# Start and end of a two-layer graph attention kernel written out in an order of their own for each engine

### What is the reference?

```python
# x (128, 128, 384), adj (128, 128, 128): 128 graphs of 128 nodes; 12 heads of 32
def layer0(x, adj, Wq, Wk, Wv, bv, Wo, bo):
    q, k, v = x @ Wq.T, x @ Wk.T, x @ Wv.T + bv            # split into 12 heads
    scores = einsum('bqhd,bkhd->bhqk', q, k) * 384 ** -0.5 + (adj + adj)
    p = softmax(scores)                                     # rows of zeros give 0
    return einsum('bhqk,bkhd->bqhd', p, v) @ Wo.T + bo

def layer1(x, adj, Wq, bq, Wk, bk, Wv, bv, beta):
    q, k, v = x @ Wq + bq, x @ Wk + bk, x @ Wv + bv         # split into 12 heads
    scores = einsum('bhqd,bhkd->bhqk', q, k) / sqrt(32) + beta * adj
    scores = where(adj > 0, scores, -9e15)
    return einsum('bhqk,bhkd->bhqd', softmax(scores), v)

x = layernorm(x + layer0(x, adj, ...))
return layernorm(x + layer1(x, adj, ...))
```

### What was edited?

Bodies -2 to 2 and bodies 62 to 68 are no longer made from the common body: each engine has a function `first` and a function `last` with the same calls written out one after the other, each engine's in an order of its own. Bodies 3 to 7 and the loop keep their code. The splitting of the weights moves in among the calls of `first`. Nothing is computed that wasn't before, and nothing is left out; buffers and PSUM banks are the same. On ACT and DVE the splitting of Wq, Wk and Wv of layer 0 stood ahead of the first transposed x; now x comes first. Splitting the layer 1 weights stood in one block on ACT (ahead of body 0) and on POOL (behind body 0); now it is spread. PE's `first` has all six q and k products of pair 0 and its first scores ahead of the products for v. The diff, cut:

```diff
--- before.py
+++ after.py
@@ -40,7 +40,7 @@
 
 
 
-FIRST, LAST = -2, PAIRS + 4
+BODY_FROM = 3
 LOOP_FROM = 8
 LOOP_N = PAIRS - 2 - LOOP_FROM
 assert LOOP_N % 2 == 0
@@ -97,16 +97,16 @@
     return isinstance(r, int) and r + off == n
 
 
-def iterations(eng, body, after_loop=None):
-    for n in range(FIRST, LOOP_FROM):
+def iterations(eng, first, body, last, after_loop=None):
+    first()
+    for n in range(BODY_FROM, LOOP_FROM):
         body(0, n)
     with eng.bass.Fori(0, LOOP_N // 2, engines=bass.OrderedEngineSet([eng.engine]), hint_back_edge=True) as turn:
         for u in range(2):
             body(2 * turn, LOOP_FROM + u)
     if after_loop:
         after_loop()
-    for n in range(LOOP_FROM + LOOP_N, LAST + 1):
-        body(LOOP_N, n - LOOP_N)
+    last()
 
...
                 spread_probs(1, m4, 1)
-                if not is_peeled(r, off, -1):
-                    load_adj0(p1)
+                load_adj0(p1)
                 spread_probs(0, m1, 1)
                 load_adj1(m2)
                 store(m5, 1)
                 spread_probs(1, m3, 0)
                 spread_probs(0, n, 0)
-                if not is_peeled(r, off, -2):
-                    load_x(p2)
+                load_x(p2)
                 store(m4, 0)
 
-            iterations(sp, body)
+            def first():
+                q0, q1, q2, q3, q4 = (Pair(0, k) for k in range(5))
+                load_adj1(q0)
+                load_adj0(q1)
+                load_x(q1)
+                spread_probs(0, q0, 0)
+                load_adj0(q2)
+                load_x(q2)
+                spread_probs(0, q0, 1)
+                load_x(q3)
+                spread_probs(0, q1, 0)
+                spread_probs(0, q1, 1)
+                load_x(q4)
+                spread_probs(0, q2, 0)
+                load_adj0(q3)
+
+            def last():
+                z0, z1, z2, z3, z4, z5, z6 = (Pair(LOOP_N, PAIRS - 1 - k - LOOP_N) for k in range(7))
+                spread_probs(1, z5, 1)
+                spread_probs(0, z2, 1)
+                load_adj1(z3)
+                spread_probs(1, z4, 0)
...
+                store(z5, 1)
...
+                spread_probs(1, z2, 0)
...
+                spread_probs(1, z0, 0)
...
+                store(z0, 0)
+                store(z0, 1)
+
+            iterations(sp, first, body, last)
...
-            iterations(pe, body, after_loop)
+            def first():
+                q0, q1, q2, q3, q4 = (Pair(0, k) for k in range(5))
+                transpose_x(q0, 0, 0)
+                transpose_x(q0, 1, 0)
+                project_qk(0, q0, 0, 0)
+                project_qk(0, q0, 1, 0)
+                project_qk(0, q0, 2, 0)
+                project_qk(0, q0, 3, 0)
+                project_qk(0, q0, 4, 0)
+                project_qk(0, q0, 5, 0)
+                scores(0, q0, 0, 0)
+                project_v(0, q0, 0, 0)
+                project_v(0, q0, 1, 0)
+                transpose_x(q1, 0, 0)
+                transpose_x(q1, 1, 0)
+                scores(0, q0, 1, 0)
+                project_qk(0, q1, 0, 0)
+                project_v(0, q1, 0, 0)
+                project_qk(0, q1, 1, 0)
+                project_qk(0, q1, 2, 0)
+                project_qk(0, q1, 3, 0)
+                project_qk(0, q1, 4, 0)
+                project_v(0, q1, 1, 0)
+                transpose_x(q2, 0, 0)
+                transpose_x(q2, 1, 0)
+                attend(0, q0, 0, 0)
+                project_qk(0, q1, 5, 0)
+                scores(0, q1, 0, 0)
+                project_qk(0, q2, 0, 0)
+                project_qk(0, q2, 1, 0)
+                scores(0, q1, 1, 0)
+                project_out0(q0, 0, 0)
+                attend(0, q0, 1, 0)
...
+                project_qk(0, q3, 3, 0)
+                project_qk(1, q0, 5, 0)
+                project_v(1, q0, 0, 0)
+                project_v(1, q0, 1, 0)
+                project_qk(0, q3, 4, 0)
...
+                project_qk(0, q3, 5, 0)
+
+            def last():
+                z0, z1, z2, z3, z4, z5 = (Pair(LOOP_N, PAIRS - 1 - k - LOOP_N) for k in range(6))
+                scores(0, z1, 0, LOOP_N)
+                transpose_x(z0, 1, LOOP_N)
+                project_qk(1, z3, 0, LOOP_N)
+                project_qk(1, z3, 1, LOOP_N)
+                transpose_out1(z5, 0, LOOP_N)
+                project_qk(1, z3, 2, LOOP_N)
...
+                scores(0, z1, 1, LOOP_N)
+                project_qk(0, z0, 4, LOOP_N)
...
+                project_qk(0, z0, 5, LOOP_N)
+                attend(1, z4, 0, LOOP_N)
...
+                project_qk(1, z2, 5, LOOP_N)
+                scores(0, z0, 1, LOOP_N)
+                project_v(1, z2, 0, LOOP_N)
+                project_out0(z1, 1, LOOP_N)
+                scores(1, z2, 0, LOOP_N)
+                transpose_out1(z4, 1, LOOP_N)
...
+                scores(1, z1, 0, LOOP_N)
+                project_out0(z0, 1, LOOP_N)
+                project_v(1, z1, 0, LOOP_N)
+                attend(1, z2, 0, LOOP_N)
+                transpose_x1(z0, 0, LOOP_N)
+                project_v(1, z1, 1, LOOP_N)
+                transpose_out1(z2, 0, LOOP_N)
...
+                transpose_out1(z2, 1, LOOP_N)
+                attend(1, z1, 0, LOOP_N)
+                scores(1, z0, 0, LOOP_N)
+                transpose_out1(z1, 0, LOOP_N)
+                scores(1, z0, 1, LOOP_N)
+                attend(1, z1, 1, LOOP_N)
+                transpose_out1(z1, 1, LOOP_N)
+                attend(1, z0, 0, LOOP_N)
+                project_v(1, z0, 1, LOOP_N)
+                transpose_out1(z0, 0, LOOP_N)
+                attend(1, z0, 1, LOOP_N)
+                transpose_out1(z0, 1, LOOP_N)
+
+            iterations(pe, first, body, last, after_loop)
...
-                if is_peeled(r, off, -1):
-                    high_weights(WO0)
                 qk_out(1, m2, 0, r)
                 exps(1, m3, 0, 4, 6)
...
-                if is_peeled(r, off, -1):
-                    high_weights(WQ1, WK1, WV1)
-
-            high_weights(WQ0, WK0, WV0)
-
-            iterations(act, body)
+
+            def first():
+                q0, q1, q2, q3, q4 = (Pair(0, k) for k in range(5))
+                high_xT(q0, 0)
+                high_xT(q0, 1)
+                high_weights(WQ0)
+                high_weights(WK0)
+                qk_out(0, q0, 0, 0)
+                high_weights(WV0)
+                qk_out(0, q0, 1, 0)
+                qk_out(0, q0, 2, 0)
+                qk_out(0, q0, 3, 0)
+                qk_out(0, q0, 4, 0)
+                qk_out(0, q0, 5, 0)
+                exps(0, q0, 0, 0, 4)
+                high_weights(WO0)
+                exps(0, q0, 0, 4, 12)
+                high_weights(WQ1)
+                high_xT(q1, 0)
+                high_xT(q1, 1)
+                qk_out(0, q1, 0, 0)
...
+                exps(0, q0, 1, 10, 12)
+                high_xT(q2, 0)
+                high_weights(WK1)
+                qk_out(0, q1, 5, 0)
...
+                exps(0, q1, 0, 8, 10)
+                high_o0T(q0, 1)
...
+                qk_out(0, q3, 5, 0)
+
+            def last():
+                z0, z1, z2, z3, z4, z5, z6 = (Pair(LOOP_N, PAIRS - 1 - k - LOOP_N) for k in range(7))
+                exps(1, z4, 0, 2, 6)
+                high_xT(z0, 1)
...
+                high_o0T(z0, 1)
+                exps(1, z2, 1, 6, 8)
+                norm_apply0(z0, 0)
+                exps(1, z2, 1, 8, 12)
+                values_out1(z1, 0)
...
+                qk_out(1, z0, 4, LOOP_N)
+                exps(1, z1, 1, 6, 12)
+                norm_apply1(z2, 0)
+                qk_out(1, z0, 5, LOOP_N)
+                values_out1(z0, 0)
+                out1T_out(z1, 0)
+                exps(1, z0, 0, 0, 12)
+                norm_apply1(z2, 1)
+                out1T_out(z1, 1)
+                exps(1, z0, 1, 0, 12)
+                norm_apply1(z1, 0)
+                out1T_out(z0, 0)
+                values_out1(z0, 1)
+                norm_apply1(z1, 1)
+                out1T_out(z0, 1)
+                norm_apply1(z0, 0)
+                norm_apply1(z0, 1)
+
+            iterations(act, first, body, last)
...
-                if is_peeled(r, off, -1):
-                    low_weights(WO0)
                 flip_probs(0, m1, 1)
                 attention_out1(m4, 0)
                 negate(0, n, 0, (0, 1, 2, 3))
...
-            low_weights(WQ0, WK0, WV0)
-
-            iterations(dve, body)
+            def first():
+                q0, q1, q2, q3, q4 = (Pair(0, k) for k in range(5))
+                low_xT(q0, 0)
+                low_xT(q0, 1)
+                low_weights(WQ0)
+                low_weights(WK0)
+                low_weights(WV0)
+                negate(0, q0, 0, (0, 1, 2, 3))
+                values_out0(q0, 0)
+                abs_max(q0, 0)
+                inverse_sums0(q0, 0)
+                values_out0(q0, 1)
+                low_xT(q1, 0)
+                low_xT(q1, 1)
+                flip_probs(0, q0, 0)
```

(309 more changed lines are left out.)

228 lines of the change are left out of this document (added).

### What did one profiled run look like?

One profiled execution on the slowest core, in us unless ns is written; L12 is line 12 of the kernel. 1 busy time (PEld: TensorE's weight loads), 2 busy tenths in 40 slices (PEclk: granted clock), 3 DMA queues, 4 the chain that ended last, 5 costly groups with the idle time before them and its releaser, 6 DMA issues.

```text
span 2123.8 us, 86803 instructions
## 1 busy us (share of the span) xinstructions
PE 2046.2 (96%) x23808; PEld 1923.4 (91%) x23808; DVE 1814.6 (85%) x8324; ACT 1888.1 (89%) x7816; POOL 1643.1 (77%) x2187
## 2 busy tenths in 40 slices
PE   5799999999999999999999999999999999999984
PEld 5799999999999999999999999999999999999973
DVE  3578888888988988888988988988989888888875
ACT  4489999999999999999999999999999999999975
POOL 2667877888877878878878888888888888787774
PEclk9899999999999999999999999999999999999997
DMA  4245555555555555555555555555555555555554
GB/s 134 58 101 136 135 130 136 132 128 135 132 136 127 133 139 124 136 135 128 138 134 130 137 133 130 141 131 126 139 132 129 134 132 136 127 132 139 118 122 107
DMA packets 225439, 274.19 MB, mean 129 GB/s; under 512 B 25681, under 2 KB 225361, under 8 KB 225361
## 3 DMA queue, kind: packets, MB, share of 16 engines
q1 hardware_dynamic: 225360, 273.26, 53.5%
HBM read 46.67 MB, written 25.17 MB: 34 GB/s over the span
## 4 chain that ended last, share of the span: by engine, by line
PE 87%; POOL 4%; issue 3%; DMA 3%; SPq 2%; DVE 1%; ACT 0%; POOLq 0%; DVEq 0%
PE r_bank L356 22%; PE r_bank L357 21%; PE r_bank L358 21%; PE s_bank L407 10%; PE r_bank L423 8%; DMA prob0T<-flip 2%; PE r_bank L339 2%; PE r_bank L349 2%; PE r_bank L435 2%; SPq L291 1%; POOL prob L924 1%; POOL flip L897 1%; DVE flip L711 1%; POOL w_lo L845 0%; DMA stage<-in_L_gnn_Wv_dram 0%
## 5 line engine op out<-in xcount | busy, mean ns | idle before, releaser
L586 ACT ACTIVATE prob<-neg_s,heads 128x128 f32<-128x128 f32 x3072 | 1191.1, 394 | 18.7 <-DVE flip L711 11.1
L586 ACT ACTIVATION_READ_ACCUMULATOR prob<-neg_s,heads 128x1 f32 x3072 | 594.2, 193 | 0.0
L924 POOL TENSOR_TENSOR prob<-prob,heads 128x512 f32<-128x512 f32 x384 | 389.2, 1042 | 98.7 <-DVE heads L783 98.7
L897 POOL TENSOR_TENSOR flip<-neg_s 128x768 f32<-128x768 f32 x128 | 235.8, 1842 | 186.6 <-DMA prob0T<-flip 171.3
L356 PE MATMUL r_bank<-xT_hi,w_hi 128*128 128x256 f32 x1152 | 357.9, 311 | 14.6 <-DVE xT_lo L717 13.6
L695 DVE CUSTOM_DVE_ANT_0 neg_s<-s_bank,bias 128x128 f32<-128x128 f32 x1536 | 333.5, 286 | 20.6 <-PE s_bank L407 18.9
L695 DVE CUSTOM_DVE_ANT_0 neg_s<-s_bank,adj 128x128 f32<-128x128 f32 x1536 | 333.8, 286 | 2.3 <-PE s_bank L407 1.6
L356 PE MATMUL r_bank<-x1T_hi,w_hi 128*128 128x256 f32 x1152 | 330.8, 287 | 3.8 <-DVE x1T_lo L717 3.8
L358 PE MATMUL r_bank<-xT_hi,w_lo 128*128 128x256 f32 x1152 | 327.9, 285 | 0.0
L357 PE MATMUL r_bank<-xT_lo,w_hi 128*128 128x256 f32 x1152 | 327.9, 285 | 0.0
L357 PE MATMUL r_bank<-x1T_lo,w_hi 128*128 128x256 f32 x1152 | 325.0, 282 | 0.0
(11 more groups left out here) (85 smaller groups left out, 5493.6 us busy)
## 6 DMA issues: line engine op xcount, KB each, us to landing
prob0T<-flip SPq DMA_DIRECT2D x512, 192.0 KB, 3.6
prob1T<-stage SPq DMA_DIRECT2D x512, 192.0 KB, 3.6
x_in<-in_x_dram SPq DMA_DIRECT2D x128, 192.0 KB, 3.3
out_dram<-y SPq DMA_DIRECT2D x128, 192.0 KB, 2.3
adj<-in_adj_dram SPq DMA_DIRECT2D x256, 64.0 KB, 2.7
prob<-in_L_gnn_Wq_dram SPq DMA_DIRECT2D x1, 576.0 KB, 5.6
prob0T<-in_L_gnn_Wk_dram SPq DMA_DIRECT2D x1, 576.0 KB, 6.5
stage<-in_L_gnn_Wv_dram SPq DMA_DIRECT2D x1, 576.0 KB, 7.6
```

Source lines behind the costliest of these rows:

```text
L586: act.activation(prob[layer][:, h, :], neg_s[layer][:, h, :], ACT.Exp, bias=neg_max[layer][:, h:h + 1], scale=-1.0, accum_out=row_sum[laye ...
L897: pool.tensor_tensor(fold_a, neg_s[0][:, :, 0:N // 2], neg_s[0][:, :, N // 2:N], ALU.add).then_inc(fold_steps, 1)
L924: pool.tensor_tensor(prob[0][:, hs, :], prob[0][:, hs, :], inv_sum0[:, hs].unsqueeze(2).to_broadcast([P, HC, N]), ALU.mult).then_inc(probn ...
```

### How fast was the old version?

| what | value |
|---|---|
| median of 3 runs (lowest, highest) | 2124.54 us (2122.32, 2125.64) |
| profiled execution: its time, its span | 2125.58 us, 2123.8 us |
| busy: PE, ACT, DVE, POOL | 96%, 89%, 85%, 77% |
| matmuls on PE | 23808, that is 372 a pair |
| PE busy in 0:50, 50:100, 100:150 us | 29.07, 36.65, 47.70 us |
| PE busy in 1950:2000, 2000:2050, 2050:2100, 2100:2124 us | 48.67, 40.45, 39.83, 5.64 us |
| granted TensorE clock in 50:100, 200:233 and 2050:2100 us | 0.86, 1.00, 0.91 |
| PE's waits in 0:110 us | 34.0 us, of them 13.6 for `xT_lo`, 8.4 for `x_in`, 4.3 for `prob0T` |
| PE's waits in 1985:2124 us | 31.3 us, of them 11.8 for `prob1T`, 5.9 for `o1T`, 4.5 for `v` of layer 1 |

### What did the forecast say?

PE was taken to bound the unchanged middle, and layer 0's ring the fill and drain. From 2124.5 us, less 6 (start), 3.4 (long hop) and 3 (tail), it came to about 2112 us, range 2099 to 2121.

### Did it help?

The kernel needs nearly the same time, 0.46% less.

| | before | after |
|---|---|---|
| median of 6 runs each, side by side | 2122.45 us | 2113.41 us |
| lowest, highest | 2120.98, 2125.64 | 2110.78, 2115.41 |
| ratio of after to before, with its 95% interval | | 0.9954 [0.9941, 0.9967] |
| profiled execution: its time, its span | 2125.58, 2123.8 us | 2112.39, 2110.6 us |
| busy on PE, share of the span | 96% | 97% |

The change makes the kernel faster by 9.0 us by the medians, and by 0.46% by the ratio, which is 9.8 us of 2122.45. The two profiled executions differ by more, 13.2 us, as that of before was among its slowest and that of after among its faster ones; sizes are therefore taken from times, and places from traces.

What follows compares the result with a forecast made beforehand.

Steps and rivals of the forecast that it cites:

- a start worth 6 us: Fill: first normalisation about 7 us earlier, passed on to the loop, less 1 us for weight splits in POOL's way.
- one long hop of the drain worth 3.4: Drain, ring of layer 0: one hop takes 19.26 us instead of 15.88; calls ordered for it give back 3.4 us.
- a tail worth 3: Serial tail behind layer 0's last attention: putting the last product for v behind the scores gives an estimated 3 us.
- The ring of layer 0 sets the pace of the fill, and its lead is passed on whole: Fill and drain: fold, normalise, transpose, spread set the pace, 15.88 us a hop; an earlier start reaches the loop.
- x no longer behind the weight Wv, 4 us: Start: x's low part waits behind Wv until 15.45 us; with x first, PE can start about 4 us sooner.
- ACT's three layer 1 splits and the v products out of the way, 3 us together: Start: first scores ahead of v products, and ACT's layer 1 splits out of the first exponentials' way: 3 us more.
- The first normalisation about 7 us earlier: Fill: the first normalisation, at 39.51 us before, comes about 7 us earlier.
- The strongest way to the other side: Fill or drain: an engine stands at a late input, losing one 15.9 us hop; would end near 2134 us.

### Why was the prediction right, and where it missed?

The forecast was 2112 us in a range of 2099 to 2121, with a start worth 6 us, one long hop of the drain worth 3.4 and a tail worth 3. The kernel took 2113.41 us. The main cause was the right one: the kernel is faster because x and the first scores no longer stand behind the splitting of weights, so that the ring of layer 0 starts 9.4 us sooner (its first fold at 25.07 us for 34.44). With the new start alone the kernel took 2114.78 us against 2123.49, ratio 0.9958 [0.9941, 0.9975], 8.9 us of the whole change's 9.8 by its ratio (0.9954). With the new end alone it took 2121.50 us, ratio 0.9991 [0.9982, 1.0001], about 1.9 us. The sum came out right by luck: the start was put too low, 6 us for 8.9, and the end too high, 6.4 us for 1.9, and the two misses cancel.

- **The ring of layer 0 sets the pace of the fill, and its lead is passed on whole: right from graph 9 on.** In the ring POOL folds and normalises, DVE transposes and DMAs spread, one graph after the other. The fold of the first graph starts at 25.07 us instead of 34.44, that of graph 9 8.6 us sooner, and that of graph 121 still 8.9 us sooner. Between graphs 9 and 121 all eight kernels (before, after and six variants of them) took 1768.6 to 1769.8 us. Within the fill it is less exact: from graph 1 to graph 9 the lead shrank by 0.8 us in the whole change and grew by 0.6 and 1.7 us in two kernels with the same start, and by 1.9 us with x first alone. A first stage that starts 9 us sooner ends the kernel 9 us sooner, although in most of the time PE is the engine that is never idle.
- **x no longer behind the weight Wv, 4 us: right in kind, low in size.** PE's first product moved from 15.54 to 10.23 us, 5.3 us. With that step alone (the splitting of the layer 0 weights put behind x) the ring was 5.0 us ahead at graph 9 and the kernel took 2119.66 us against 2123.49, ratio 0.9984 [0.9975, 0.9994].
- **ACT's three layer 1 splits and the v products out of the way, 3 us together: the first half right, the second wrong.** Before, DVE read the first scores at 31.74 us because it stood in order at the low part of the next x, whose high part ACT made only behind three weight splits of 1.15 us each; in the whole change it reads them at 20.79 us and waits for the scores themselves. DVE's timeline before, and after:

```profile
31.27 0.56 DVE L717 TENSOR_TENSOR xT_lo<-r_bank,xT_hi 128x384 fp32r<-128x384 f32 x1 [2.91 <-ACT xT_hi L505]
31.74 0.28 DVE L695 CUSTOM_DVE_ANT_0 neg_s<-s_bank,adj 128x128 f32<-128x128 f32 x1
```

```profile
20.79 0.29 DVE L1124 CUSTOM_DVE_ANT_0 neg_s<-s_bank,adj 128x128 f32<-128x128 f32 x1 [5.43 <-PE s_bank L458]
```

  With these splits moved as well, graph 9's fold came another 2.5 us sooner, and the kernel took 2117.93 us against 2119.66 without that move. Putting the first v products back ahead of the scores, with all else of the change kept, cost nothing: 2112.57 us, ratio to before 0.9946 [0.9929, 0.9963]. In the new order POOL was held until 25.1 us by another pair's residual, so scores that were ready sooner weren't taken up sooner, and what remained was made good within nine graphs. The rest of the start's gain, 1 to 3 us at graph 9, was isolated by no run, and three kernels with the same start lie up to 1.7 us apart there.
- **The first normalisation about 7 us earlier, less 1 us for the weight splits left on POOL, so 6 us for the start: too small.** The first normalisation came 10.2 us earlier, at 29.28 us for 39.51, and at graph 9 the lead was 8.6 us, and 9.8 and 10.3 us in the two other kernels with the same start. So 0 to 1.6 us were lost on the way, where 1 us had been put; too small was the 7 us.
- **The step that failed: the long hop of the drain would give back 3.4 us.** It took 19.22 us before and takes 20.47 now; in the four kernels with the old end it is 18.96 to 19.88 us, in the four with the new one 20.14 to 20.57. I had taken it for a bad order that a better one would mend. But in this hop DVE stands for 1.5 to 3.7 us and POOL for 2.6 to 4.1 us with no releaser (nothing that the profile names ends the wait), in every one of eight traces, and always ahead of their 76th and 52nd instruction behind the loop, whatever that instruction is: with 20 and 8 semaphore increments put in front, the waits moved to other calls and stayed at 76 and 52, and the hop stayed at 20.57 us. Those places of the instruction streams, and no input, make the waits, and the last section has the instruction packets that come with their ends. An order of calls can only choose on what they fall. In the old one DVE's fell late in its subtractions (1.52 us); in the new one it falls on the fifth of twelve subtractions of layer 1, which stand ahead of the ring's transposition. POOL has normalised at 1993.90 us, and DVE transposes only at 1997.64:

```profile
1991.53 0.28 DVE L1124 CUSTOM_DVE_ANT_0 neg_s<-s_bank,bias 128x128 f32<-128x128 f32 x1
1991.74 0.08 DVE L1124 DVE_READ_ACCUMULATOR2_ANT heads<- 128x1 f32 x1
1995.47 0.29 DVE L1124 CUSTOM_DVE_ANT_0 neg_s<-s_bank,bias 128x128 f32<-128x128 f32 x1 [3.65 <-issue]
...
1997.17 0.55 DVE L1092 TENSOR_TENSOR y<-r_bank,x_bo 128x384 f32<-128x384 f32 x1
1997.64 1.77 DVE L1140 STREAM_TRANSPOSE flip<-prob 128x1536 f32<-128x1536 f32 x1
```

  These are lines of DVE's timeline in the kernel after. The 3.65 us in the third of them make up nearly all of the 3.74 us from the end of the normalising to the transposition. Even without them the hop would not have been short, since POOL's wait holds its end: with the streams shifted, DVE transposed 3.1 us sooner and the buffer was free at 2002.45 us, but POOL stood for 3.5 us at its instruction 52 and folded at 2006.37. Before the change the buffer was free at 2013.20 us and the fold came at 2015.64. An order in which POOL's instruction 52 stands behind that fold wasn't tried, and so no run shows that without the two waits the hop would take the usual 15.9 us.
- **The tail gives 3 us by putting the last product for v behind the scores: size right, reason wrong.** From the last fold to the end it is 72.8 to 73.6 us with the new end and 75.6 to 76.5 with the old one. But the scores that were to come sooner weren't waited for: before, they were begun at 2085.97 us and DVE took the first of them at 2090.36, held by the transposition for the graph ahead. What bounds the tail is layer 1's own ring with its single buffer `stage`. Its last five transpositions in DVE's timeline before:

```profile
2069.62 1.78 DVE L711 STREAM_TRANSPOSE stage<-prob 128x1536 f32<-128x1536 f32 x1 [0.44 <-DMA prob1T<-stage]
2080.49 1.72 DVE L711 STREAM_TRANSPOSE stage<-prob 128x1536 f32<-128x1536 f32 x1
2088.55 1.78 DVE L711 STREAM_TRANSPOSE stage<-prob 128x1536 f32<-128x1536 f32 x1 [3.12 <-DMA prob1T<-stage]
2097.58 1.78 DVE L711 STREAM_TRANSPOSE stage<-prob 128x1536 f32<-128x1536 f32 x1 [1.21 <-DMA prob1T<-stage]
2105.22 1.78 DVE L711 STREAM_TRANSPOSE stage<-prob 128x1536 f32<-128x1536 f32 x1 [2.69 <-DMA prob1T<-stage]
```

  and after:

```profile
2058.97 1.78 DVE L1140 STREAM_TRANSPOSE stage<-prob 128x1536 f32<-128x1536 f32 x1
2067.63 1.72 DVE L1140 STREAM_TRANSPOSE stage<-prob 128x1536 f32<-128x1536 f32 x1
2076.01 1.78 DVE L1140 STREAM_TRANSPOSE stage<-prob 128x1536 f32<-128x1536 f32 x1 [1.06 <-DMA prob1T<-stage]
2084.71 1.78 DVE L1140 STREAM_TRANSPOSE stage<-prob 128x1536 f32<-128x1536 f32 x1 [1.25 <-DMA prob1T<-stage]
2092.26 1.78 DVE L1140 STREAM_TRANSPOSE stage<-prob 128x1536 f32<-128x1536 f32 x1 [2.00 <-DMA prob1T<-stage]
```

  The last three hops have kept their 7.5 to 9.0 us, and from the last transposition to the end it is 18.6 and 18.3 us. The first hop is shorter, 8.66 us for 10.87, and the way from the last fold of layer 0 to the first line is 21.1 us for 22.4. Ahead of the transposition at 2080.49 us ACT stood among the exponentials at a copy of the next pair's q, which PE had not yet made. ACT's timeline before:

```profile
2076.41 0.47 ACT L542 ACTIVATE q1T<-r_bank,bq1s 128x256 f32<-128x256 f32 x1 [1.76 <-PE r_bank L358]
```

  In the new order six of the eight exponentials that followed it go ahead of that copy. That this makes the 2.2 us was read from the two traces and not tried by itself.
- **The strongest way to the other side, a hop of 15.9 us lost because an engine stands at a badly placed call: it did not happen.** The nearest to it is that the new order puts DVE's 3.65 us ahead of the ring's transposition.

### What carries over to other kernels?

When a ring of single buffers sets the pace of the fill, look for what stands in order ahead of the first item of the ring: here two kinds of weight splitting, 5.0 and 2.5 us at graph 9, while the v products ahead of the first scores cost nothing, as the next engine wasn't free until later anyway. Check the terms of a sum one by one: here two of them missed by 3 and 4.5 us in opposite directions, and the total hid it. Before an ordering is blamed for a long step, ask whether the profile names a releaser for its idle time; an "issue" wait that stays at the same count of instructions in two different orders isn't the order's. In the tail look for the last ring that is still full, since all in front of its pace is slack.

### What did the runs show of the hardware?

Behind the hardware loop two engines stand still at a fixed place in their instruction streams: in all eight traces DVE idled for 1.5 to 3.7 us ahead of instruction 76 and POOL for 2.6 to 4.1 us ahead of instruction 52 behind the loop's last branch, and 20 or 8 extra instructions in front did not move the place. From 340 to 1975 us, within the loop, neither engine has one such wait in the traces of before and after. ScalarE has a place of this kind as well, its instruction 29 behind the branch: it idles ahead of it for 1.4 to 1.9 us in seven of the traces and for 0.6 us in the one with extra instructions on the other two engines, and in six of the eight the profile names nothing that it waits for.

The packets of the instruction queues fit that. The DMA view of the kernel before for the stretch from 340 to 1960 us has only one queue, and from 1960 us to the end three (queue, kind: packets, MB, share of 16 engines):

```profile
q1 hardware_dynamic: 177182, 215.00, 55.5%
```

```profile
q1 hardware_dynamic: 15060, 18.99, 48.6%
q8 instruction: 10, 0.16, 0.4%
q14 instruction: 15, 0.12, 0.2%
```

So no instruction packet is traced in that stretch of the loop, and they come again behind it. Their times go with the waits. POOL's wait ends at 2014.55 us before and at 2005.46 after, and these are the DMA views of 2013.0 to 2013.4 us before and of 2003.9 to 2004.3 us after:

```profile
q14 instruction: 1, 0.01, 4.8%
```

```profile
q14 instruction: 1, 0.01, 4.8%
```

In all eight traces a packet of 8192 bytes on queue 14 has landed 1.18 to 1.24 us before POOL's wait ends, however long the wait was (2.56 to 4.07 us), and another 1.3 to 1.5 us before DVE's ends. A late input would not keep the same count and the same distance in two orders of calls and with the streams shifted. The traces have no event that ties a packet to an engine, so that the packet is what ends the wait is inferred, though from two regularities that agree. The Trainium skill, page "Runtime: NRT & Kernel Launch", section "Instruction fetch mechanics", says that instructions are streamed in blocks of 16 KiB over a DMA queue that the sequencer drives, that crossing into the next block is mostly hidden, and that a taken branch breaks the sequential prefetch. The trace agrees on blocks of 16 KiB on queue 8 (ten packets with 0.16 MB together), while those on queue 14 have 8 KiB. On "mostly hidden" the measurement decides otherwise for this place, 1.5 to 4.1 us. What the branch has to do with it no run here shows: both waits stand well behind the loop's last branch, 76 and 52 instructions on.
